# Attention scores of a head pair on two row halves of TensorE

### What does this kernel compute?

```python
x = x + attn_a(layernorm(x))       # 16 heads of 64, segments of 32 (first layer)
x = x + ffn(layernorm(x))
x = x + attn_b(layernorm(x))       # the change is here
x = x + ffn(layernorm(x))

def attn_b(x, w_qkv, w_proj, b_proj):          # x: 16 x 512 x 128, 16 heads of 8
    Q, K, V = split(x @ w_qkv)
    Q, K = rope(Q), rope(K)
    attn = einsum('bqhd,bkhd->bhqk', Q, K) * scale
    attn = softmax(where(causal, attn, -1e9))
    return einsum('bhqk,bkhd->bqhd', attn, V).reshape(B, S, dim) @ w_proj + b_proj
```

### What does the change do?

Queries are kept as pairs, like keys. Each score matmul reads 64 rows, the upper or lower half by the head, and the two heads of a pair come one after the other into two banks. A mask is added in two matmuls of 64 rows: one for the first 64 rows of the mask, one for the last 64, with the columns that the mask leaves at zero left out. The constants for this are loaded twice, once in each row half. The copies of the transposed queries are one of full height on ScalarE and one on VectorE. The score pass issues both heads of a pair at once, behind the waits of both items.

```diff
-        QT = sb("b_QT", [P, HB, N], BF16)
+        QT = sb("b_QT", [P, HB // 2, N], BF16)
...
-                     + [(2, h, 1, 1) for h in range(HB - 4, HB)] + [(1, h, 2, 1) for h in range(HB // 2, HB, 2)]
-                     + [(0, h, 4, 1) for h in range(HB // 2, HB, 4)])
+                     + [(2, h, 1, 1) for h in range(HB - 4, HB)] + [(1, h, 2, 1) for h in (8, 9, 12, 13)]
+                     + [(0, h, 4, 1) for h in (8, 9)])
...
+            for a in range(2):
+                for r in range(2):
+                    to, of = slice(HROW * a, HROW * (a + 1)), slice(HROW * r, HROW * (r + 1))
+                    sp.dma_start(idhf[to, r, :], ident[of, :]).then_inc(s_const, 16)
+                    sp.dma_start(maskf[to, r, :], causal[of, 0, :]).then_inc(s_const, 16)
+                    sp.dma_start(maskTf[to, r, :], causal[of, 1, :]).then_inc(s_const, 16)
...
-        CONSTS = 15 * 16
+        CONSTS = 26 * 16
...
+        def score_item(n_):
+            hp, k, a = n_ // NPAIR, n_ % NPAIR // 2, n_ % 2
+            return 2 * hp + a, k
...
# VectorE
-                for half_ in range(2):
-                    dve.wait_ge(s_qT, i * 2 + (half_ + 1))
-                    nc.vector.tensor_copy(q_rows(half_, 1), tps_rows(half_, 1)).then_inc(s_qTo, 1)
+                dve.wait_ge(s_qT, i * 2 + 2)
+                nc.vector.tensor_copy(q_rows(1), tps(Q_BANKS[1])).then_inc(s_qTo, 1)
...
# ScalarE
-                for half_ in range(2):
-                    act.wait_ge(s_qT, i * 2 + (half_ + 1))
-
-                    nc.scalar.activation(q_rows(half_, 0), tps_rows(half_, 0), ACT.Copy).then_inc(s_qTe, 1)
+                act.wait_ge(s_qT, i * 2 + 1)
+                nc.scalar.activation(q_rows(0), tps(Q_BANKS[0]), ACT.Copy).then_inc(s_qTe, 1)
...
# TensorE, maximum pass
-                for b in range(banks):
-                    each = [(h0 + b * (nh // banks) + k, k * w) for k in range(nh // banks)]
-                    for h, at in each:
-                        nc.tensor.matmul(ps[:, b0 + b, at:at + w], QT[:, h, cols_of(c)], KT[:, h // 2, 0:w],
-                                         start=(at == 0), stop=False, skip_group_check=True)
-                    for h, at in each:
-                        last = nc.tensor.matmul(ps[:, b0 + b, at + c * P:at + w], idb[:], maskb[:, 0, :],
-                                                start=False, stop=True, skip_group_check=True)
+                each = [(h0 + 2 * k + b, k * w, b0 + b) for k in range(nh // banks) for b in range(banks)]
+                for h, at, bank in each:
+                    rows = head_rows(h)
+                    nc.tensor.matmul(ps[:, bank, at:at + w], QT[rows, h // 2, cols_of(c)], KT[rows, h // 2, 0:w],
+                                     start=(at == 0), stop=False, skip_group_check=True)
+                for r in range(2):
+                    for h, at, bank in each:
+                        rows = head_rows(h)
+                        last = nc.tensor.matmul(ps[:, bank, at + c * P + HROW * r:at + w], idh[rows, r, :], maskb[rows, r, HROW * r:],
+                                                start=False, stop=(r == 1), skip_group_check=True)
...
# TensorE, score pass
+            def scores(i, n_):
+                if n_ % 2:
+                    return
+                scores_ready(i, n_)
+                scores_ready(i, n_ + 1)
+                h, k = score_item(n_)
                 for m, (j, at, w) in enumerate(T_ITEMS[k]):
-                    nc.tensor.matmul(ps[:, head_bank(n_), at:at + w], KT[:, h // 2, cols_of(j)], QT[:, h, j * P:N],
-                                     start=(m == 0), stop=False, skip_group_check=True)
+                    for a in range(2):
+                        rows = head_rows(a)
+                        nc.tensor.matmul(ps[:, head_bank(n_ + a), at:at + w], KT[rows, h // 2, cols_of(j)], QT[rows, h // 2, j * P:N],
+                                         start=(m == 0), stop=False, skip_group_check=True)
                 for m, (j, at, w) in enumerate(T_ITEMS[k]):
-                    last = nc.tensor.matmul(ps[:, head_bank(n_), at:at + P], idb[:], maskb[:, 1, :],
-                                            start=False, stop=True, skip_group_check=True)
-                last.then_inc(s_T, 1)
+                    for r in range(2):
+                        for a in range(2):
+                            rows = head_rows(a)
+                            last = nc.tensor.matmul(ps[:, head_bank(n_ + a), at:at + HROW * (r + 1)], idh[rows, r, :], maskTb[rows, r, 0:HROW * (r + 1)],
+                                                    start=False, stop=(r == 1), skip_group_check=True)
+                            if m == len(T_ITEMS[k]) - 1 and r == 1:
+                                last.then_inc(s_T, 1)
```

More of the change, by code:

```diff
@@ L675, in mlp_attn_mlp_layers @@
         idb = sb("b_idb", [P, P], BF16)
+        idhf = sb("b_idhf", [P, 2, P])
+        idh = sb("b_idh", [P, 2, P], BF16)
         maskf = sb("b_maskf", [P, 2, P])
         maskb = sb("b_maskb", [P, 2, P], BF16)
+        maskTf = sb("b_maskTf", [P, 2, P])
+        maskTb = sb("b_maskTb", [P, 2, P], BF16)
         warm = sb("b_warm", [P, 1])
@@ L749, in mlp_attn_mlp_layers @@
         NTI = len(T_ITEMS)
+        NPAIR = 2 * NTI
         PT_AT = (0, 512, 1024)
@@ L850, in _ @@
             for dst, src in ((wb, w_qkv), (wp, w_proj), (wa, attn_w), (wn, next_w), (cosb, rope_cos), (sinb, rope_sin),
-                             (idf, ident), (maskf, causal)):
+                             (idf, ident)):
                 sp.dma_start(dst[:], src).then_inc(s_const, 16)
+            for a in range(2):
[4 more added lines that the diff above has]
+                    sp.dma_start(maskTf[to, r, :], causal[of, 1, :]).then_inc(s_const, 16)
             for dst, src in ((bp, b_proj), (nb, next_b)):
@@ L873, in shift @@
                     row, of = HROW * a + SROW, a * (MB // 2)
-                    sp.dma_start(QT[row:row + MROW, 8 * half_ + a:8 * half_ + 8:2, :],
+                    sp.dma_start(QT[row:row + MROW, 4 * half_:4 * half_ + 4, :],
                                  mT[of:of + MB // 2, half_, :]).then_inc(s_mq, 16)
@@ L920, in head_bank, with q_rows @@
             return 2 + n_ % 2 if n_ < OVERLAP else 2 + n_ % 4
[L922 to L926, removed]
+        def q_rows(half_):
+            return QT[:, 4 * half_:4 * half_ + 4, :].rearrange("p h (c k) -> p (h c) k", c=NC)
+        def score_item(n_):
+            hp, k, a = n_ // NPAIR, n_ % NPAIR // 2, n_ % 2
+            return 2 * hp + a, k
         @block.vector
@@ L932, in _ @@
             nc.vector.tensor_copy(maskb[:], maskf[:]).then_inc(s_set, 1)
+            nc.vector.tensor_copy(idh[:], idhf[:]).then_inc(s_set, 1)
+            nc.vector.tensor_copy(maskTb[:], maskTf[:]).then_inc(s_set, 1)
             nc.vector.memset(half[:], -0.5).then_inc(s_set, 1)
@@ L937, in fill @@
             def fill():
-                for zero in (va, st, QT):
+                for zero in (va, st):
                     nc.vector.memset(zero[:], 0.0).then_inc(s_fill, 1)
-                dve.wait_ge(s_fill, 3)
+                dve.wait_ge(s_fill, 2)
                 nc.vector.memset(va[:, :, :, DB:DB + 1].rearrange("p c h v -> p (c h) v"), 1.0).then_inc(s_fill, 1)
@@ L1049, in maximum @@
                 S = ps[:, b0:b0 + banks, 0:nh // banks * w].rearrange("p b (h w) -> p b h w", w=w)
-                nc.vector.tensor_reduce(nm[:, 0, c, h:h + nh].rearrange("p (b h) -> p b h", b=banks), S,
-                                        AX.X, ALU.max, negate=True).then_inc(s_Sc, 1)
+                to = (nm[:, 0, c, h:h + nh].rearrange("p (h b) -> p b h", b=2) if banks == 2
+                      else nm[:, 0, c, h:h + 2 * nh - 1:2].unsqueeze(1))
+                nc.vector.tensor_reduce(to, S, AX.X, ALU.max, negate=True).then_inc(s_Sc, 1)
             def shift(i, half_):
@@ L1115, in _ @@
         def _(pool):
-            pool.wait_ge(s_set, 3)
+            pool.wait_ge(s_set, 5)
             def mlp(step, second, n, i, par):
@@ L1219, in probabilities @@
             def probabilities(i, n_):
-                h, k = n_ // NTI, n_ % NTI
+                h, k = score_item(n_)
                 w = sum(x[2] for x in T_ITEMS[k])
@@ L1231, in attn @@
                 if part == "filled":
-                    act.wait_ge(s_fill, 4 + NC)
+                    act.wait_ge(s_fill, 3 + NC)
                 elif part == "rows":
@@ L1259, in _ @@
             nc.tensor.transpose(ps[:, 0, 0:NVEC], vecs[:], idf[0:NVEC, 0:NVEC]).then_inc(s_cT, 1)
-            pe.wait_ge(s_set, 3)
+            pe.wait_ge(s_set, 5)
             pe.wait_ge(s_cols, 1)
@@ L1264, in cols_of, with head_rows @@
                 return slice(c * P, (c + 1) * P)
+            def head_rows(h):
+                return slice(HROW * (h % 2), HROW * (h % 2 + 1))
             def mlp(step, second, n, i, par):
@@ L1342, in maximum @@
                     pe.wait_ge(s_kTc, i * 2 + 2)
```

(13 more changed lines are left out.)

### Where does the old version spend its time?

One profiled execution on the slowest core, in us unless ns is written; L12 is line 12 of the kernel. 1 busy time (PEld: TensorE's weight loads), 2 busy tenths in 40 slices (PEclk: granted clock), 3 DMA queues, 4 the chain that ended last, 5 costly groups with the idle time before them and its releaser, 6 DMA issues. The chain is left out here.

```text
span 3101.6 us, 102138 instructions
## 1 busy us (share of the span) xinstructions
PE 2599.0 (84%) x44065; PEld 1776.9 (57%) x44225; DVE 1978.5 (64%) x3530; ACT 1596.7 (51%) x2243; POOL 1053.4 (34%) x728
## 2 busy tenths in 40 slices
PE   5888888888888888888888748999999999999977
PEld 4666666666666666666666624555555555555543
DVE  4666666666666666666666547666666666666663
ACT  4544545544455454445445325555555555555554
POOL 5545545545454455445445311111111111111110
PEclk8999999999999999999999979999999999999998
DMA  1000000000000000000000030000000000000000
GB/s 35 8 8 8 8 8 7 7 8 8 8 8 6 8 8 8 8 7 7 8 8 8 5 93 8 19 18 18 18 18 18 18 18 18 18 18 18 18 12 8
DMA packets 58484, 42.84 MB, mean 14 GB/s; under 512 B 7419, under 2 KB 52006, under 8 KB 58150
## 3 DMA queue, kind: packets, MB, share of 16 engines
q1 hardware_dynamic: 58150, 37.49, 4.2%
HBM read 28.31 MB, written 8.39 MB: 12 GB/s over the span
## 5 line engine op out<-in xcount | busy, mean ns | idle before, releaser
L364 POOL TENSOR_TENSOR a_rc<-a_rc,a_rn 128x1024 f32<-128x1024 f32 x128 | 302.0, 2380 | 466.0 <-DVE a_rn L268 466.0
L1050 DVE TENSOR_REDUCE b_nm<-b_ps 128x2 f32<-128x1024 f32 (+6 forms) x432 | 394.6, 944 | 47.7 <-PE b_ps L1357 42.3
L1223 ACT ACTIVATE b_PT<-b_ps 128x512 f32<-128x512 f32 (+1 forms) x768 | 351.1, 531 | 66.3 <-PE b_ps L1401 65.1
L491 PE MATMUL a_ps<-a_wqkv,a_xnT 128*128 128x512 f32 x768 | 378.6, 631 | 0.5 <-ACT a_xnT L409 0.5
L441 ACT ACTIVATE a_sT<-a_ps 128x1024 f32<-128x1024 f32 x128 | 131.1, 1024 | 344.2 <-PE a_ps L479 344.2
L513 PE MATMUL a_ps<-a_mem,a_sT 64*32 64x65 f32 x16384 | 221.3, 238 | 63.2 <-issue 44.4
L322 DVE TENSOR_TENSOR a_mem<-a_ps,a_mem 128x1040 f32<-128x1040 f32 x128 | 158.4, 1237 | 154.9 <-PE a_ps L559 154.9
L513 PEld LDWEIGHTS a_ps<-a_mem,a_sT 64*32 64x32 f32 x16384 | 191.4, 111 | 99.1 <-issue 96.9
L1354 PE MATMUL b_ps<-b_KT,b_QT 128*128 128x256 bf16 (+3 forms) x992 | 220.9, 302 | 27.7 <-DVE b_nm L1050 18.3
L479 PE MATMUL a_ps<-a_idf,a_rc 128*128 128x128 f32 x1024 | 144.8, 289 | 118.0 <-DVE a_prevv L132 117.9
L1398 PE MATMUL b_ps<-b_QT,b_KT 128*128 128x128 bf16 (+3 forms) x960 | 219.9, 298 | 13.7 <-DVE b_nm L1050 13.3
(11 more groups left out here) (161 smaller groups left out, 5309.8 us busy)
## 6 DMA issues: line engine op xcount, KB each, us to landing
b_w<-in_L_ffn_w_dram SPq DMA_DIRECT2D x64, 256.0 KB, 3.0
a_xin<-in_L_attn_a_x_dram SPq DMA_DIRECT2D x64, 64.0 KB
x_dram<-a_xout SPq DMA_DIRECT2D x64, 64.0 KB
out_dram<-b_x SPq DMA_DIRECT2D x16, 256.0 KB, 2.3
a_wqkv<-in_L_attn_a_w_qkv_dram SPq DMA_DIRECT2D x4, 256.0 KB, 5.5
b_QT<-b_mT SPq DMA_DIRECT2D x64, 12.0 KB
a_wqkv<-in_L_attn_a_w_qkv_dram SPq DMA_DIRECT2D x1, 512.0 KB, 4.4
a_wout<-in_L_attn_a_w_out_dram SPq DMA_DIRECT2D x2, 256.0 KB, 4.1
```

The lines of the kernel that those rows point to most:

```text
L364: nc.gpsimd.tensor_tensor(r, r, rn[:, i, :], ALU.add).then_inc((s_qr, s_kr)[i], 1)
L491: last = nc.tensor.matmul(ps[:, b0 + j, :], xnT[:], wq[:, c:c + 512], start=True, stop=True)
L1050: nc.vector.tensor_reduce(nm[:, 0, c, h:h + nh].rearrange("p (b h) -> p b h", b=banks), S, AX.X, ALU.max, negate=True).then_inc(s_Sc, 1)
L1223: nc.scalar.activation(PT[:, h // HG % 2, h % HG, PT_AT[k]:PT_AT[k] + w], ps[:, head_bank(n_), 0:w], ACT.Exp, scale=float(DB) ** -0.5).the ...
```

### How fast was the old version?

| | us |
|---|---|
| runs | 3099.82, 3100.44, 3101.08 |
| profiled execution's own time | 3103.37 |
| its span | 3101.6 |
| TensorE matmul busy | 2599.0 (84%) |
| VectorE busy | 1978.5 (64%) |
| ScalarE busy | 1596.7 (51%) |
| GpSimd busy | 1053.4 (34%) |

### Faster or slower?

New time over old: 1.0114, so slower.

The change makes the kernel slower: 3136.94 us median of four runs (3133.34 to 3141.37) against 3100.76 us; the ratio is 1.0114, 95% interval 1.0095 to 1.0132. The profiled execution took 3134.84 us, its span is 3133.1 us. The whole second block, from its first load to the end of the profile, grew from 1310.6 to 1343.7 us: 5.8 us up to the first exponential, 22.1 in the fifteen batches up to the last one's first exponential, 5.2 behind it. So the mean batch is 1.5 us longer and not 2.00: in three batches of the kernel before a short fall of the clock of its own adds 1.4 us, and the inner batches of the kernel after take 76.5 to 78.7 us.

A forecast was written before the change was run, and what follows sets the result against it. No engine was taken as full between the passes, with VectorE and ScalarE close behind TensorE. Savings of 2.6 us a batch, 42 us in all, less about 4 for loads and some for weight loads, gave 3068 us, range 3028 to 3110.

The forecast's parts named there:

- TensorE's scores halve in pairs, and doubled masks stay cheap, 8 us in all: Second-layer batch: 17.6 us of score streaming about halves, doubled mask matmuls stay near 7 us; little of these 8 us on the path.
- Query copies save about 1.0 us a batch: Ahead of the first maximum: VectorE's two copies took 2.37 us; one full-height copy on each engine saves about 1.0 us.
- Maximum pass saves 1.2 us: Maximum pass of a second-layer batch: 1.2 us of VectorE's 2.2 us idle time goes.
- Plain score pass saves 1.3 us: Plain score pass of a batch: 48 exponentials are 21 us on ScalarE, whose gaps shrink by 1.3 us.
- The pair wait: Overlapped stage, two score banks: a pair waits for both earlier exponentials, so double buffering is lost; charged 0.9 us a batch.
- 11 more loads cost about 4 us: Constant loads of the kernel: 11 more of them return about 4 us of the gain.
- The rival that was named for slower: Row halves don't overlap or doubled weight loads take 55 ns each, overlapped stage loses over 2 us: 3135 us; slower 0.16.

### Why was the prediction wrong?

Forecast was 3068 us, 3028 to 3110, with 0.74 for faster; measured is 3136.94 us, 1.0114 times the time before. **The main cause is TensorE's granted clock.** In the batch that was followed it was 1.00 (2.4 GHz) all through before, and fell to 0.50 (1.2 GHz) for 13.5 of the 78.40 us after. With ten extra matmuls, whose results nobody reads, put into TensorE's gaps just ahead of the fall, and nothing else changed, the clock stayed at 1.00 in nearly all batches, a batch took 75.12 us, and the ratio to the kernel before went from 1.0114 to 0.9955. In the profiles the second block took 1310.6 us before, 1343.7 after and 1299.2 with the ten matmuls: 44.5 us come back, more than the whole loss of 33.1. The same price shows with nothing added to TensorE's work: with the first twelve score items of a batch issued one head at a time, three of sixteen batches kept the clock and took 74.0 us, the inner ones with a fall 77.4 to 78.0.

The stages of a batch in us. "Clock held" is the changed kernel with those ten matmuls; the last column has the forecast and the measured change, clock held less before.

| stage | before | after | clock held | forecast, measured |
|---|---|---|---|---|
| maximum pass (feed-forward's bias add to first exponential) | 22.91 | 22.38 | 22.38 | -1.2, -0.53 |
| first twelve exponentials (overlapped) | 7.40 | 10.90 | 9.00 | +0.9, +1.60 |
| the other 36 | 18.50 | 18.81 | 17.43 | -1.3, -1.07 |
| up to the next bias add (last outputs, rows, projection, query copies) | 27.59 | 26.31 | 26.31 | -1.0, -1.28 |
| batch | 76.40 | 78.40 | 75.12 | -2.6, -1.28 |

The bias adds start at 2474.05, 2491.42 and 2484.17 us, the last exponentials end at 2522.86, 2543.51 and 2532.98.

Step by step:

- *What failed: the clock isn't in the sum at all.* Every duration was taken at 1.00, and the shortening of TensorE's work was read as harmless at worst. In the 5.00 us from the last two large maxima on, TensorE was busy 3.56 us before and 1.71 after, waiting 1.04 us for a maximum, then 0.96 and 0.93 us for pairs of exponentials. Then the clock halved; the scores, masks and outputs behind it ran at half speed, which cost 1.90 us in the overlapped stage and 1.38 in the plain pass.
- *TensorE's scores halve in pairs, and doubled masks stay cheap, 8 us in all:* right in mechanism, the size too large. Two matmuls of 512 columns on the two row halves let the next start after 0.23 us, one of 128 rows took 0.22 before; eight masks of a pair item pass in 0.18 us. The Trainium skill, page "TensorE: Matmul & The Clock Gate", section "Part 3: Packing small matmuls — row/col tiling", says that small matmuls at different tile positions of the array run concurrently; the trace agrees, 0.23 us for two. TensorE's busy time of a batch fell by some 5 us at full clock (69.1 to 66.5, of which 2.7 are the extra matmuls).
- *Query copies save about 1.0 us a batch:* right, 1.28 us. Up to their start the last stage takes 24.04 us in both kernels; from there to the bias add it takes 3.55 us before and 2.27 after.
- *Maximum pass saves 1.2 us:* right in sign, mis-sized; 0.53 us. VectorE was nearly full there and stayed so: 20.17 us busy of 21.96.
- *Plain score pass saves 1.3 us:* right at full clock, 1.07 us; with the fallen clock it lost 0.31.
- *The pair wait (both heads' scores wait until both exponentials before them are done) costs 0.9 us in the overlapped stage:* near, but somewhat small. In the changed kernel at clock 1.00 the first twelve exponentials took 9.00 us in pairs with the gaps filled and 7.87 singly with nothing added, 1.13 us less. Put alone into the kernel before, the wait stretched them from 7.40 to 8.81 us and cost 19 us in all (ratio 1.0057). The other 0.47 us of the stage's 1.60 were not in the sum.
- *11 more loads cost about 4 us:* too small. From the second block's first load to the first feed-forward's last activation it takes 45.8 us instead of 39.6, 6.2 more.
- *The rival that was named for slower, row halves that don't overlap or weight loads in turn, 3135 us:* its time came out, by luck, its mechanism did not; the overlap is there.

The pair wait isn't the root of the fall. With the first twelve score items issued singly the clock still went to 0.50 in thirteen of sixteen batches (ratio 1.0046), and with the pair wait on 128-row matmuls it stayed at 1.00 but for one short dip between 1900 and 2800 us. Falls in most batches came only in kernels with row halves and nothing in the gaps. Nor do extra matmuls help by themselves: in the kernel before, at clock 1.00, three ahead of each of seven items made it 1.0093 times as long.

By parts at full clock the change in pairs is worth 1.28 us a batch, 20 us, less some 6 for the loads; the measured 0.9955 is 14 us. That is less than half of the forecast 32, so the sum would have been too hopeful without the fall too, by the maximum pass and the overlapped stage above all. Single items at full clock, 74.0 us a batch, would save 2.4; sixteen of these less the loads are some 32 us, an estimate from three batches that no run bears out, since the clock fell in the others.

### What carries over to other kernels?

When a change makes TensorE's work shorter in a stretch where it already waits for other engines, price that stretch at both clock levels: the work saved may be paid back at half speed in the stretch behind it. Look at the granted clock by windows and not at busy time, which fell here on every engine but GpSimd while the kernel got slower. To test for it, put matmuls that nobody needs into the gaps just before the clock falls: if more work makes it faster, and does nothing of the kind where the clock holds anyway, the clock was the loss. They must not stand in front of work that is ready. And look at single batches: where the clock falls in some and not in others, the same code gives its price without any edit.

### What did the runs show of the hardware?

The clock fell with no idle time of TensorE above 1.04 us on record just before it: busy 1.71 of 5.00 us, in short pieces, then 0.50 for 13.5 us, though TensorE was busy 12.85 us of these. The Trainium skill, page "TensorE: Matmul & The Clock Gate", section "A second HAM failure mode: psum-queue depth-cycling", describes a kernel in which TensorE idles briefly and often between groups of matmuls while it goes round the PSUM banks, and its clock swings between the two levels; the trace of the changed kernel agrees, with waits of 1.04, 0.96 and 0.93 us in a stage with two banks for scores and two for maxima, and 0.50 behind them.

What tips the clock stays open; the busy time of the stretch ahead doesn't tell it alone. With single score items TensorE was busy 1.99 of 4.00 us in a batch that fell and 1.98 of the same 4.00 in one that kept 1.00; with the pair wait on 128-row matmuls, which kept it, 2.16.

Nor is it the same in every batch: with single items and extra matmuls in the first gaps the clock was 0.94 on average from 1900 to 2200 us and 1.00 from 2200 to 2800, with the same code in each batch.
